# Where the last two chunks' output projections stand in the hand-over from convolution to attention

### Which function is being tuned?

```python
x = x + _L0_conv_ref(_gn(x), ...)      # ends in: out @ out_w + out_b
t = _to_tokens(x)                      # (4, 1024, 128)
t = t + _L1_attn_ref(_ln_t(t), W)      # softmax((t W) t^T / sqrt(128)) t, per image
t = t + _L1_ffn_ref(_ln_t(t), ...)
```

### What was edited?

On TensorE the six blocks of chunks 6 and 7 (images 1 to 3) no longer stand among the transposes and the keys. They follow as one run of 18 matmuls behind the second score tile (`scores(1, 1)`), and the transposes and keys of pairs 4 and 5 follow behind them. On ScalarE the two residual copies stand between the first and the second exp, and the copies for pairs 4 and 5 behind the second exp. VectorE and GpSimd are unchanged, and so is the amount of work.

```diff
--- before.py
+++ after.py
@@ -733,20 +733,16 @@
             copy_normed(2)
             copy_keys(1)
             copy_normed(3)
-            def residual_rest(k):
-                sc.wait_ge(conv_out, k + 1)
+            copy_keys(2)
+            copy_keys(3)
+            exps(0, 0)
+            for i, k in enumerate((CHUNKS - 2, CHUNKS - 1)):
+                sc.wait_ge(conv_out, CHUNKS - 1 + i)
                 residual_of(k, 1, B)
-
-            copy_keys(2)
-            residual_rest(CHUNKS - 2)
-            copy_keys(3)
-            copy_normed(4)
-            exps(0, 0)
-            copy_normed(5)
-            copy_keys(4)
             exps(1, 1)
-            residual_rest(CHUNKS - 1)
-            copy_keys(5)
+            for j in (4, 5):
+                copy_normed(j)
+                copy_keys(j)
             attend(0, True, False)
             attend(1, True, False)
             with sc.Fori(0, PAIRS - LEAD - 2) as j:
@@ -1031,35 +1027,25 @@
                 if ahead:
                     keys(p + LEAD)
 
-            def project_rest(k, n):
-                if n == 1:
-                    pe.wait_ge(res1_first, k - CHUNKS + 3)
-                project(k, n, n + 1, conv_out if n == B - 1 else None)
-
             normed_to_t(0)
             pe.wait_ge(samp_t_done, CHUNKS)
-            project_rest(CHUNKS - 2, 1)
             normed_to_t(1)
             keys(0)
-            project_rest(CHUNKS - 2, 2)
             normed_to_t(2)
             keys(1)
-            project_rest(CHUNKS - 2, 3)
             normed_to_t(3)
             keys(2)
             pe.wait_ge(normed_t1, TILES // 2)
             pe.wait_ge(keyed_done, 1)
             scores(0, 0)
             keys(3)
-            normed_to_t(4)
-            project_rest(CHUNKS - 1, 1)
             pe.wait_ge(keyed_done, TILES // 2)
             scores(1, 1)
-            keys(4)
-            normed_to_t(5)
-            project_rest(CHUNKS - 1, 2)
-            project_rest(CHUNKS - 1, 3)
-            keys(5)
+            project(CHUNKS - 2, 1, B, conv_out)
+            project(CHUNKS - 1, 1, B, conv_out)
+            for j in (4, 5):
+                normed_to_t(j)
+                keys(j)
             pe.wait_ge(res1_done, CHUNKS + 1)
 
             for p in range(PAIRS):
```

### What does the profiler show before the change?

The page is one execution under the profiler, slowest core; times in us unless marked ns, Lnnn a source line. Parts: engine busy times, 40 slices in busy tenths (PEclk is TensorE's granted clock), DMA queues, the critical chain, the costliest instruction groups (busy, mean ns, idle before and its releaser), DMA issues.

```text
span 682.3 us, 11125 instructions
## 1 busy us (share of the span) xinstructions
PE 587.8 (86%) x3518; PEld 435.4 (64%) x3518; DVE 565.8 (83%) x1028; ACT 234.0 (34%) x343; POOL 338.8 (50%) x407
## 2 busy tenths in 40 slices
PE   5989969888879588689786779999999999989995
PEld 4567556565556465466564667767777778775774
DVE  4679999999999699789999999956777667654877
ACT  6064405307116107006207000144454444414431
POOL 7505794888578658748667960201222121114222
PEclk9889959999899789969979889999999999999998
DMA  7096403003003006000000000000000000004111
GB/s 190 34 344 216 130 0 108 4 3 110 0 2 111 0 1 251 22 1 3 0 1 4 1 1 1 0 1 1 1 1 1 1 0 1 1 1 125 40 39 47
DMA packets 26238, 30.71 MB, mean 45 GB/s; under 512 B 5572, under 2 KB 18324, under 8 KB 26196
## 3 DMA queue, kind: packets, MB, share of 16 engines
q1 hardware_dynamic: 24094, 29.77, 13.3%
q0 software_dynamic: 1408, 0.36, 0.6%
q10 hardware_dynamic: 694, 0.01, 0.1%
HBM read 25.07 MB, written 5.05 MB: 44 GB/s over the span
## 4 chain that ended last, share of the span: by engine, by line
PE 38%; POOL 15%; DVE 15%; DMA 14%; issue 12%; POOLq 3%; ACT 1%; DVEq 1%; SPq 0%; ACTq 0%
DMA got<-padded,cell_now 11%; PE banks L1013 9%; PE pair L993 8%; DVE prod L1605 7%; POOL got L1258 6%; PE pair L1081 4%; PE banks L1003 4%; PE banks L1119 4%; PE banks L894 4%; DVE stencil L1546 2%; POOL cell_now L1254 2%; PE pair L838 2%; DMA padded<-stage 1%; POOL place L1337 1%; POOLq L1314 1%
## 5 line engine op out<-in xcount | busy, mean ns | idle before, releaser
L894 PE MATMUL banks<-ident,prod 128*128 128x128 f32 x1440 | 219.7, 295 | 63.5 <-DVE prod L1605 61.8
L894 PEld LDWEIGHTS banks<-ident,prod 128*128 128x128 f32 x1440 | 174.1, 150 | 125.3 <-DVE prod L1605 101.1
L1605 DVE TENSOR_TENSOR prod<-shifted,stencil 128x1024 f32 (+3 forms) x208 | 216.0, 1079 | 0.1
L1363 POOL TENSOR_TENSOR rstd_now<-mv_now,neg_half 128x2 f32<-128x2 f32 x32 | 23.0, 718 | 119.0 <-DVE mv_now L1656 119.0
L838 PE MATMUL pair<-xg,dw_diag 128*128 128x512 f32 x144 | 73.9, 614 | 1.4 <-DVE xg L1417 1.4
L1258 POOL DMA_INDIRECT got<-padded,cell_now x44 | 63.6, 1446 | 19.0 <-issue 10.1
L1013 PEld LDWEIGHTS banks<-shifted 128*128 128x128 f32 x512 | 60.2, 192 | 8.1 <-issue 6.1
L1013 PE MATMUL banks<-shifted 128*128 128x128 f32 x512 | 63.3, 277 | 2.3 <-ACT shifted L714 1.4
L993 PE MATMUL pair<-shifted 128*128 128x512 f32 x128 | 60.6, 596 | 0.1
L1671 DVE TENSOR_REDUCE neg_max<-pair 128x1 f32<-128x1024 f32 x32 | 39.2, 1224 | 23.1 <-PE pair L993 22.0
L1538 DVE TENSOR_TENSOR outer<-hats 128x800 f32<-128x800 f32 x56 | 56.1, 1001 | 1.2
(11 more groups left out here) (250 smaller groups left out, 920.7 us busy)
## 6 DMA issues: line engine op xcount, KB each, us to landing
shifted<-padded SPq DMA_DIRECT2D x42, 256.0 KB, 4.0
shifted<-padded SPq DMA_DIRECT2D x14, 640.0 KB, 8.5
res<-in_x_dram SPq DMA_DIRECT2D x4, 512.0 KB, 6.2
padded<-stage SPq DMA_DIRECT2D x4, 512.0 KB, 11.2
stage<-in_L_ffn_W_dram SPq DMA_DIRECT2D x16, 128.0 KB, 2.2
out_dram<-res SPq DMA_DIRECT2D x16, 128.0 KB, 1.8
got<-padded,cell_now POOLq DMA_INDIRECT x44, 3.0
padded<-stencil SPq DMA_DIRECT2D x2, 228.0 KB, 2.6
```

Of the source, the lines that this page charges most:

```text
L894: mm = pe.matmul(acc_of(c, r), prod[:, slot, r * G:(r + 1) * G, :].rearrange("p g c -> p (g c)"), ident[:, :], is_transpose=True, start=(t ...
L1605: ins = ve.tensor_tensor(prod[:, dx:dx + n, :, :], shifted[:, dx:dx + n, bass.ds(((c % HALF) * ROWS + dy) * G, ROWS * G), :], stencil_of[: ...
```

### What were the times without the change?

| what | value |
|---|---|
| time, median of 3 runs | 683.08 us (682.96 to 684.17) |
| the profiled execution's own time | 684.17 us |
| its span in the profile | 682.3 us |
| TensorE (PE) busy | 587.8 us, 86% |
| VectorE (DVE) busy | 565.8 us, 83% |
| ScalarE (ACT) busy | 234.0 us, 34% |
| GpSimd (POOL) busy | 338.8 us, 50% |
| PE busy between 436.20 and 443.60 us | 7.29 of 7.40 us, granted clock 1.00 |
| PE busy between 443.60 and 451.70 us | 7.83 of 8.10 us, granted clock 1.00 |
| PE busy between 470 and 530 us | 59.49 of 60.00 us, granted clock 1.00 |

### Faster or slower?

The kernel now needs 1.0% more time.

| | before | changed |
|---|---|---|
| time, median | 683.62 us (4 runs) | 690.89 us (4 runs, 689.71 to 691.69) |
| ratio, 95% interval | | 1.0105 (1.0084 to 1.0127) |
| span of the profiled execution | 682.3 us | 688.9 us |
| VectorE's first token statistics start | 435.44 us | 434.87 us |
| first scores start | 443.62 us | 443.06 us |

The median of before holds four runs here, one more than ahead of the prediction. The change cost 7.27 us. I read the hand-over from VectorE's first token statistics on, since that point itself moves between executions (from 434.12 to 435.44 us over the eight profiles of this document): to the first value matmul it took 18.95 us before and 26.04 us with the change, 7.09 us more. Everything behind it took the same time. So nearly the whole loss lies in this stretch.

What follows compares the result with a forecast made beforehand. TensorE looked like the limit in the hand-over, but VectorE's normalisation set the first scores. A 5.8 us later start gave 683.1 + 5.8 = 688.9, less a little for closing gaps: 688.7 us, range 686.5 to 690.3.

Steps and rivals of the forecast that it cites:

- The first scores do not come sooner: Hand-over to attention: VectorE's fourth normalisation sets the first scores; removing chunk 6's blocks frees about 2.4 us, nothing comes forward.
- the strongest way to the other side: If TensorE's queue sets the first scores, they start 2.4 us earlier, time about 682.8 us; chance of faster 0.03.
- The uncovered blocks and the relay behind the second exp: Behind the second scores: six uncovered blocks take 4.8 us, relay about 2.4 us; first probability transposes 5.8 us later.
- six steps of 0.4 us: Pairs 4 and 5 behind the second exp: serial copy (0.4 us), keys (0.4 us) and copy, about 2.4 us.
- Nothing absorbs the shift: Steady attention: TensorE busy 59.49 of 60 us between 470 and 530, clock 1.00, so the 5.8 us stays.
- the clock term: New idle stretches of the hand-over: a clock fall would add to the loss; no row showed one, no size given.

### Why was the prediction off: the direction and the waits held, the clock was left out?

**Main cause.** The change was slower by 7.3 us (683.62 to 690.89) for two reasons, both between 443 and 461 us. Six projection blocks that had filled TensorE's waits now stand where nothing covers them, and behind them come, one after the other, ScalarE's copies and TensorE's keys for token pairs 4 and 5 (the relay): 5.6 us more. And in the relay's waits TensorE's clock falls to half: 1.5 us more in the first profiled execution and 3.0 us in the second. With ten dummy matmuls in the two waits and nothing else altered, the clock stayed at 1.00 and the stretch from VectorE's first token statistics to the first value matmul fell from 26.04 to 24.56 us; before the change it was 18.95.

**The first scores do not come sooner: right.** The prediction held that VectorE's fourth normalisation, not TensorE's queue, sets them, although the chain of waits showed TensorE. They started 8.18 us after the first statistics before, 8.19 with the change. With chunk 6's three blocks put back and the clock held up by dummies, the stretch was 2.39 us shorter than with the dummies alone: in their old place these blocks cost nothing. So the strongest way to the other side, in which the first scores start 2.4 us earlier, fell.

**The uncovered blocks and the relay behind the second exp: right, size too.** The prediction added the six blocks behind the second scores, ScalarE's residual copies and second exp, and then a relay of 2.4 us, and so put the first probability transposes 5.8 us later. At full clock, with the dummies, they started 21.96 us after the first statistics against 16.30 before: 5.7 us. The relay took 2.5 us there (454.81 to 457.32 us). One detail was off without effect on the sum: the prediction counted six steps of 0.4 us, but the transposes do not wait for the last key copy (457.62 us), and the five steps that count take 0.5 us each on average. The 5.6 us by which the stretch grew at full clock break up in two ways. By place of the blocks: putting chunk 6's three blocks back gains 2.39 us, and what is left, chunk 7's three blocks with the relay, is 3.22 us. By mechanism: with the transposes, keys and copies of pairs 4 and 5 done ahead of and between the blocks, and the second exp ahead of the residual copies, the late blocks cost 3.3 us (stretch 22.26 us); the serial order of exp, copies and keys behind them adds 2.3 us. With the second exp alone put ahead of the residual copies, pair 4's copy came 1.1 us earlier and the stretch was 25.13 us, so a good 1 us of it hangs on the order of ScalarE's queue.

**Nothing absorbs the shift: right.** From the first value matmul to the end it took 227.9 to 228.0 us in before, in the change and in all variants.

**The step that failed: the clock term was set to zero.** The prediction named a fall of the clock in the new idle stretches, said that no row of the stretch showed one, and added nothing for it. The clock was indeed 1.00 in the hand-over of the kernel before, but there TensorE hardly waited (busy 7.83 of 8.10 us ahead of the first probability transposes); those rows could not show what the new waits would do. With the change TensorE waited 1.73 us and 0.63 us, and the clock was 0.50 for 3.4 us in one execution and 6.8 in another. Measured, the term is 1.5 to 3.0 us. The sum of 5.6 and that is 7.1 to 8.6 us, where 5.6 (688.7 us) was predicted. The 690.89 us lie 0.6 us above the range's upper end of 690.3; of the 2.2 us by which the forecast was too low, some 0.5 are the median of before (683.62 us, not 683.08), and the rest is of the size of the clock term.

The trace of the kernel before did show such a fall, in the convolution. Timeline of the kernel before:

```profile
134.49 2.18 PE L894 MATMUL banks<-ident,prod 128*128 128x128 f32 x12 [1.98 <-DVE prod L1605]
136.46 1.06 PE L901 MATMUL banks<-ident,stage 128*128 128x128 f32 x4
```

Stretches of it: us, us long, PE busy us (instructions), granted clock, DMA share, GB/s.

```profile
134.00:136.00 2.00, 1.47 (x10) 0.93 0.04 8
136.00:138.00 2.00, 2.00 (x12) 0.50 0.00 0
138.00:140.00 2.00, 1.47 (x8) 0.71 0.04 4
```

A wait of 1.98 us was followed, 1.2 us after its end, by some 3.4 us at 0.50, and four transposes that took 0.60 us at full clock (at 436.34 us) took 1.06. By these rows 3.4 us at half speed would have been priced at up to 1.7 us, an estimate; with it the forecast would have been about 690.4 us.

### What carries over to other kernels?

Work that fills an engine's waits for another engine is free where it stands; moved to where nothing waits, it costs its whole length, even if the chain of waits ran through it before. When a reorder makes a relay between two engines, count what the queue of the middle engine holds ahead of each copy: here the second residual copy and one exp stood in front of the first of them. And where a reorder opens waits on a TensorE that was full, price the clock at half speed for the matmuls behind the waits, and let the range reach to it, even if the rows of that stretch show full clock; rows with waits of like length elsewhere in the same trace show what follows them.

### What did the runs show of the hardware?

- The clock fell with rather short waits: single waits of 0.64 and 0.62 us in front of the two key matmuls (with the second exp ahead of the residual copies) were followed by about 3.4 us at 0.50. Yet some 2.1 us of TensorE idle time spread over the 8.2 us ahead of the first scores, with the change, left it at 1.00, and so did one wait of 0.58 us with the relay taken out.
- The same wait was not followed by the fall at the same distance: with chunk 6's blocks back the clock fell 0.1 us after the end of the wait of 1.73 us, with the change 1.2 us after it.
- With the same program and the same waits, the low clock lasted 3.4 us in one execution and 6.8 us in another, which moved the stretch by 1.55 us.
- At the low clock matmuls and transposes alike took nearly twice as long: the two score matmuls of a tile (1,024 columns) 1.88 us at 1.00 and 3.62 us at 0.50, eight transposes 1.04 and 1.91 us.
